# The memory's lines move to GpSimd in twelve steps beside the attention jobs, and the maxima run 0.6 jobs ahead

### What is the reference?

```python
def exterior(p1, p2):
    parts = jnp.stack([p1[..., i] * p2[..., j] - p1[..., j] * p2[..., i] for i, j in _PAIRS4], axis=-1)
    n = jnp.maximum(jnp.linalg.norm(parts, axis=-1, keepdims=True), 1e-12)
    return parts / n
...
scores = jnp.where(upper[None, None], -jnp.inf, scores)
attn = jax.nn.softmax(scores, axis=-1)
seq_out = jnp.einsum('bhts,bhsd->bhtd', attn, v).transpose(0, 2, 1, 3).reshape(B, T, D)
...
write_lines = exterior(w1, w2)
read_lines = exterior(r1, r2)
jw = jnp.einsum('bthi,ij->bthj', write_lines, _J6)
inc = jnp.einsum('bthi,bshi->bhts', read_lines, jw)
w = jnp.tril(DECAY ** (pos[:, None] - pos[None, :]), -1)
mem_score = jnp.einsum('bhts,ts->bht', inc * inc, w)
mem_val = x @ memv_w + memv_b
gate = jax.nn.sigmoid(x @ memg_w + memg_b)
gated = jax.nn.sigmoid(mem_score.transpose(0, 2, 1) * mem_scale[None, None, :]) * gate
gated = gated.mean(axis=-1, keepdims=True)
return (seq_out + gated * mem_val) @ out_w + out_b
```

### Which lines change?

`memory()` is gone on all three engines. GpSimd now computes written and read lines, scales both and makes all eight groups of pair products, in twelve steps that are events of the schedule: step s comes behind the split of job s-1 (steps 7, 9 and 10 are empty). VectorE keeps the two sums of squares, the bound and the reciprocals, now for both kinds of line at once and at 2.4 and 2.7 jobs; ScalarE takes the roots at 2.5. The memory's tiles start at 3.7 jobs and follow each other every 0.73 jobs. The maxima run 0.6 jobs ahead (0.45 before) and the turned rows 0.35 (0.2 before). The intermediate products of the read lines move to the tile AOT.

```diff
+LINE_STEPS = 12
+MEM_START, MEM_STEP = 3.7, 0.73
...
-        self.lead, self.rows_lead = {"causal": (0.45, 0.2), "full": (0.3, 0.15)}.get(kind, (1.4, 0.85))
+        self.lead, self.rows_lead = {"causal": (0.6, 0.35), "full": (0.3, 0.15)}.get(kind, (1.4, 0.85))
...
-            if self.kind == "causal":
-                if i > last and i == last + 1 or j and c == 1 and i <= last:
-                    put(at, 0, "mem_sums", j - 1, 0)
-                if c in (self.H // 2, self.H - 2) and i <= last:
-                    put(at, 0, "mem_write" if c == self.H // 2 else "mem_read", j, 0)
...
+        if self.kind == "causal":
+            for step in range(LINE_STEPS):
+                put(step - 1 - self.lead, 2, "lines", step, 0)
+            for at, what in ((2.4, "norms"), (2.5, "roots"), (2.7, "rnorms")):
+                put(at, 2, what, 0, 0)
+            for t in range(NT):
+                for m, what in enumerate(("mem_write", "mem_read", "mem_sums")):
+                    put(MEM_START + MEM_STEP * (t + m / 3), 0, what, t, 0)
         return self.with_norms([event for *_, event in sorted(timed)])
...
-        prods_read = [a[:, 0:3 * NT * HEADS] for a in (PT_own, OT_both)]
-        norm = sb("norm", [P, NT, HEADS])
-        rnorm = [sb(f"rnorm_{k}", [P, NT, HEADS]) for k in range(2)]
+        prods_read = [AOT[:, k * 3 * NT * HEADS:(k + 1) * 3 * NT * HEADS] for k in range(2)]
+        norm = sb("norm", [P, 2, NT, HEADS])
+        rnorm = sb("rnorm", [P, 2, NT, HEADS])
...
+        sq_read = LX_all[:, 0:n_line].rearrange("p (t h c) -> p t h c", t=NT, h=HEADS)
...
-            def memory():
-
-                pool.wait_ge(pts_ready, NT + 2)
-                pool.tensor_tensor(gates[:, :, :], mem_tok[:, :, DIM:MEM_W], mem_bias[:, DIM:MEM_W].unsqueeze(1)
-                                   .broadcast_to([P, NT, HEADS]), ALU.add).then_inc(sig_in, 1)
+            def write_lines(first, stop):
+
                 prods = [p[:, :, :] for p in prod]
                 x, y = pts[:, :, 3, :, :], pts[:, :, 0, :, :]
-                for c in range(LINE):
+                for c in range(first, stop):
                     a, b = PAIRS[c]
                     if c in (1, 4):
                         a, b = b, a
...
                     link(pool.tensor_tensor(prods[1], x[:, :, :, b], y[:, :, :, a], ALU.mult))
                     link(pool.tensor_tensor(Lw[:, :, :, PLACE[LINE - 1 - c]], prods[0], prods[1], ALU.subtract))
 
-                pool.tensor_tensor(sq[:, :, :, :], Lw[:, :, :, :], Lw[:, :, :, :], ALU.mult).then_inc(sq_ready, 1)
-
-                link(pool.tensor_tensor(memval, memval, mem_bias[:, 0:DIM].unsqueeze(1).broadcast_to([P, NT, DIM]), ALU.add))
-                pool.wait_ge(rnorm_ready, 1)
-                for half in range(2):
-                    ins = scale_lines(pool, Lw, 0, half)
-                link(ins)
+            def read_lines(first, stop):
+
+                for apart, k, at in GROUPS[first:stop]:
+                    one, other, ins = line_products(pool, 1, 2, apart, k, prods_read)
+                    link(ins)
+                    link(pool.tensor_tensor(Lr[:, :, :, at:at + k], one, other, ALU.subtract))
+
+            def memory_step(step):
+
+                if step == 0:
+
+                    pool.wait_ge(pts_ready, NT + 2)
+                    pool.tensor_tensor(gates[:, :, :], mem_tok[:, :, DIM:MEM_W], mem_bias[:, DIM:MEM_W].unsqueeze(1)
+                                       .broadcast_to([P, NT, HEADS]), ALU.add).then_inc(sig_in, 1)
+                    write_lines(0, 2)
+                elif step == 1:
+                    write_lines(2, 5)
+                elif step == 2:
+                    write_lines(5, LINE)
+                    pool.tensor_tensor(sq[:, :, :, :], Lw[:, :, :, :], Lw[:, :, :, :], ALU.mult).then_inc(sq_ready, 1)
+                    read_lines(0, 1)
+                elif step == 3:
+                    read_lines(1, len(GROUPS))
+                    pool.tensor_tensor(sq_read[:, :, :, :], Lr[:, :, :, :], Lr[:, :, :, :], ALU.mult).then_inc(sq_ready, 1)
+                elif step == 4:
+                    link(pool.tensor_tensor(memval, memval, mem_bias[:, 0:DIM].unsqueeze(1).broadcast_to([P, NT, DIM]), ALU.add))
+
+                    pool.wait_ge(rnorm_ready, 1)
+                if step in (4, 5):
+                    scale_lines(pool, Lw, 0, step - 4)
+                    link(scale_lines(pool, Lr, 1, step - 4))
+                    pair_products(pool, Lw, phiW[step - 4], step - 4).then_inc(phiw_ready, 1)
+                    pair_products(pool, Lr, phiR[step - 4], step - 4).then_inc(phir_ready, 1)
+                elif step == 6:
+                    for at in range(2, NT // 4):
+                        pair_products(pool, Lw, phiW[at], at).then_inc(phiw_ready, 1)
+                elif step in (8, 11):
+                    at = 2 if step == 8 else 3
+
+                    pool.wait_ge(mem_ready, 3 * (4 * (at - 1) - 1) + 2)
+                    pair_products(pool, Lr, phiR[at % 2], at).then_inc(phir_ready, 1)
 
...
-                    if what == "job" and mode is CAUSAL and j < NT // 4:
-                        pair_products(pool, Lw, phiW[j], j).then_inc(phiw_ready, 1)
+                    if what == "lines":
+                        memory_step(j)
...
+                    elif what == "roots":
+
+                        act.wait_ge(norm_in, 1)
+                        act.activation(norm[:, :, :, :], norm[:, :, :, :], ACT.Sqrt).then_inc(norm_out, 1)
...
-            def memory():
...
-                    if what == "job" and mode is CAUSAL and j in (1, 4, 8):
-                        g = (1, 4, 8).index(j) + 1
-                        pair_products(dve, Lr, phiR[g % 2], g).then_inc(phir_ready, 1)
+                    if what == "norms":
+
+                        dve.wait_ge(sq_ready, 2)
+                        for which, squares in enumerate((sq, sq_read)):
+                            ins = dve.tensor_reduce(norm[:, which].rearrange("p t h -> p (t h)"),
+                                                    squares[:, :, :, :].rearrange("p t h c -> p (t h) c"), AX_X, ALU.add)
+                        link(ins)
+                        dve.tensor_scalar(norm[:, :, :, :], norm[:, :, :, :], 1e-24, None, ALU.max).then_inc(norm_in, 1)
+                    elif what == "rnorms":
+
+                        dve.wait_ge(norm_out, 1)
+                        dve.reciprocal(rnorm[:, :, :, :], norm[:, :, :, :]).then_inc(rnorm_ready, 1)
...
-            def memory():
-
-
-                dve.wait_ge(pts_ready, NT + 2)
-                for apart, k, at in GROUPS:
-                    first, second, ins = line_products(dve, 1, 2, apart, k, prods_read)
-                    link(ins)
-                    link(dve.tensor_tensor(Lr[:, :, :, at:at + k], first, second, ALU.subtract))
-                sq_read = LX_all[:, 0:n_line].rearrange("p (t h c) -> p t h c", t=NT, h=HEADS)
-                link(dve.tensor_tensor(sq_read[:, :, :, :], Lr[:, :, :, :], Lr[:, :, :, :], ALU.mult))
-
-                for m, (squares, which) in enumerate(((sq_read, 1), (sq, 0))):
-                    if which == 0:
-
-                        dve.wait_ge(sq_ready, 1)
-                    link(dve.tensor_reduce(norm[:, :, :].rearrange("p t h -> p (t h)"),
-                                           squares[:, :, :, :].rearrange("p t h c -> p (t h) c"), AX_X, ALU.add))
-                    dve.tensor_scalar(norm[:, :, :], norm[:, :, :], 1e-24, None, ALU.max).then_inc(norm_in, 1)
-
-                    dve.wait_ge(norm_out, m + 1)
-                    recip = dve.reciprocal(rnorm[which][:, :, :], norm[:, :, :])
-                    if which == 0:
-                        recip.then_inc(rnorm_ready, 1)
-                        dve.wait_ge(rnorm_ready, 1)
-                    else:
-                        link(recip)
-                for half in range(2):
-                    ins = scale_lines(dve, Lr, 1, half)
-                link(ins)
-                pair_products(dve, Lr, phiR[0], 0).then_inc(phir_ready, 1)
```

More of the change, by code:

```diff
@@ L602, in scale_lines @@
             lines = dst[:, ts, :, :].rearrange("p t h c -> p (t h) c")
-            return engine.tensor_tensor(lines, lines, rnorm[which][:, ts, :].rearrange("p t h -> p (t h)").unsqueeze(2)
+            return engine.tensor_tensor(lines, lines, rnorm[:, which, ts, :].rearrange("p t h -> p (t h)").unsqueeze(2)
                                         .broadcast_to([P, TB * HEADS, LINE]), ALU.mult)
@@ L871, in _ @@
                     add_out_bias(arg, len(quads(arg.normed)))
-                    if arg is CAUSAL:
-                        memory()
                     attention(arg)
@@ L1521, in out_proj, with memory_gate @@
                     act.sem_inc(aot_ready, 1)
-            def memory():
+            def memory_gate():
                 act.wait_ge(sig_in, 1)
                 act.activation(gates[:, :, :], gates[:, :, :], ACT.Sigmoid).then_inc(sig_out, 1)
```

### Where does the old version spend its time?

One profiled execution on the slowest core, in us unless ns is written; L12 is line 12 of the kernel. 1 busy time (PEld: TensorE's weight loads), 2 busy tenths in 40 slices (PEclk: granted clock), 3 DMA queues, 4 the chain that ended last, 5 costly groups with the idle time before them and its releaser, 6 DMA issues.

```text
span 1385.4 us, 26547 instructions; the slowest of 8 cores (1373.3 to 1385.4 us)
## 1 busy us (share of the span) xinstructions
PE 1141.7 (82%) x11087; PEld 770.0 (56%) x11087; DVE 757.1 (55%) x1565; ACT 628.1 (45%) x863; POOL 126.4 (9%) x295
## 2 busy tenths in 40 slices
PE   4999999804898898896999479999889984963877
PEld 4999999401444444445899212223379982641457
DVE  5332222668887877736422588888052234744843
ACT  3343444512555555552444137777743430431663
POOL 3000000183210000000000200000000001101100
PEclk9999999855999999986999759999879996985879
DMA  6000000110211111001010121100101104203113
GB/s 137 21 16 16 17 23 1 18 18 13 26 25 22 25 24 23 13 2 39 24 38 24 20 29 16 22 13 2 32 24 31 47 8 128 65 3 83 39 39 103
DMA packets 46585, 44.01 MB, mean 32 GB/s; under 512 B 8865, under 2 KB 32514, under 8 KB 46466
## 3 DMA queue, kind: packets, MB, share of 16 engines
q1 hardware_dynamic: 46466, 42.32, 14.2%
HBM read 26.04 MB, written 5.44 MB: 23 GB/s over the span
## 4 chain that ended last, share of the span: by engine, by line
PE 59%; DVE 21%; DMA 6%; SPq 5%; ACT 4%; issue 3%; POOL 2%; DVEq 0%; ACTq 0%
PE pO L1001 17%; PE banks L988 14%; DVE negmax L1877 13%; PE pO L1203 6%; PE banks L1168 4%; DMA QS<-max_rows 4%; PE banks L1146 3%; PE pO L1217 2%; SPq L664 2%; PE banks L1126 1%; PE pO L900 1%; SPq L713 1%; DVE W L1894 1%; DVE XN L1602 1%; PE banks L929 1%
## 5 line engine op out<-in xcount | busy, mean ns | idle before, releaser
L1877 DVE TENSOR_REDUCE negmax<-banks 128x2 f32<-128x1024 f32 (+4 forms) x384 | 398.7, 1066 | 126.5 <-PE banks L1146 71.4
L1424 ACT ACTIVATE hidden<-banks,bias 128x512 f32<-128x512 f32 (+1 forms) x300 | 189.8, 662 | 259.6 <-PE banks L988 259.4
L1001 PEld LDWEIGHTS pO<-W,hidden 128*128 128x128 f32 x2256 | 263.3, 193 | 4.8
L1001 PE MATMUL pO<-W,hidden 128*128 128x128 f32 x2256 | 264.2, 276 | 0.0
L1742 DVE SCALAR_TENSOR_TENSOR X<-pO,coef,X 128x128 f32<-128x128 f32 x282 | 79.9, 345 | 311.3 <-PE pO L1001 311.2
L988 PE MATMUL banks<-XS,W1S 128*128 128x512 f32 (+1 forms) x900 | 222.0, 398 | 7.0 <-DVE W1S L1769 4.2
L1499 ACT ACTIVATE XN<-banks 128x1024 f32<-128x1024 f32 x160 | 163.4, 1025 | 104.3 <-PE banks L1126 69.6
L1146 PE MATMUL banks<-KS,QS 48*128 48x512 bf16 x704 | 136.8, 394 | 88.7 <-DVE negmax L1877 57.8
L988 PEld LDWEIGHTS banks<-XS,W1S 128*128 128x128 f32 x900 | 164.6, 198 | 39.9 <-DVE W1S L1769 5.4
L1168 PE MATMUL banks<-QS,KS 51*128 51x512 bf16 (+3 forms) x768 | 124.9, 357 | 41.1 <-DMA QS<-max_rows 23.2
L1146 PEld LDWEIGHTS banks<-KS,QS 48*128 48x128 bf16 x704 | 34.5, 95 | 196.9 <-issue 106.0
(11 more groups left out here) (233 smaller groups left out, 984.7 us busy)
## 6 DMA issues: line engine op xcount, KB each, us to landing
W<-in_L_ffn_W_dram SPq DMA_DIRECT2D x64, 256.0 KB, 3.1
k_stack_dram<-Kp SPq DMA_DIRECT2D x12, 272.0 KB, 3.7
KS<-k_stack_dram SPq DMA_DIRECT2D x28, 102.0 KB
KS<-Kp SPq DMA_DIRECT2D x52, 51.0 KB
QS<-Qp SPq DMA_DIRECT2D x50, 48.0 KB
KS<-Kp SPq DMA_DIRECT2D x52, 34.0 KB
QS<-Qp SPq DMA_DIRECT2D x50, 32.0 KB
q_stack_dram<-Qp SPq DMA_DIRECT2D x6, 256.0 KB, 3.3
```

Source lines behind the costliest of these rows:

```text
L1001: ins = pe.matmul(y[:, r * P:(r + 1) * P], hidden[u % 2][:, c, r * P:(r + 1) * P], W2[k][:, c, :], start=(c == 0), stop=(c == FC - 1))
L1424: act.activation(hidden[u % 2][:, c, 0:w], pU[c][:, 0:w], ACT.Gelu, bias=bias1[k][:, c:c + 1]).then_inc(gelu_done, 1)
L1877: dve.tensor_reduce(dst, src, AX_X, ALU.max, negate=True).then_inc(a_free, 1)
```

### How fast was the old version?

| what | value |
|---|---|
| time, median of 3 runs | 1389.63 us (1386.49 to 1504.79) |
| the profiled execution's own time | 1387.23 us |
| its span, slowest core (core 0) | 1385.4 us |
| spans of the 8 cores | 1373.3 to 1385.4 us |
| PE / DVE / ACT / POOL busy | 82% / 55% / 45% / 9% |
| mean granted clock of TensorE, core 0 | 0.894 |
| chain that ended last, by engine | PE 59%, DVE 21%, DMA 6% |

### What happened to the run time?

Change in run time: -3.7%.

The kernel took 1339.38 us (median of 4 runs, 1333.86 to 1379.29) against 1390.99 us before (median of 4 in the same comparison). The ratio to before is 0.9626, with a 95% interval of 0.9558 to 0.9695: faster by 3.7%. Every ratio in this document leaves out executions in which a die was disturbed (of the last two kernels in the table of experiments, three and two of five); that is why a median and a ratio do not always agree.

A forecast was written before the change was run, and what follows sets the result against it. It took VectorE's work on memory's lines to delay the first maxima, and VectorE's maxima to pace much of each job. -40.5 - 7 - 5.9 + 12, about -41 us, with the end -44, gave 1346 us, range 1330 to 1362.

The forecast's parts named there:

- GpSimd beside VectorE: Strongest counter-case, first six attention jobs: slowed GpSimd steps overrun, TensorE waits some 7 us each; 1388 us, no separate chance.
- The norms inside a job: Third attention job: VectorE gets both norms and the reciprocals, costing about 8 us by their durations ahead of the jobs.
- ScalarE's two table loads: Attention jobs: two table loads on ScalarE, counted within the 12 us given back.
- late splits: Attention jobs: GpSimd's heavy steps, 13 to 16 us each, may hold up a split once or twice; within the 12 us.
- The pair products off VectorE: Attention jobs: three groups of pair products, 5.9 us, go from VectorE to GpSimd.
- The leads: Some 14 attention jobs: rows 0.35 jobs ahead take 7 us off TensorE's 15.3 us wait for the turned rows' DMA.
- The denser tiles: Memory tiles within the attention's jobs: they shift work between jobs and add none.
- The tail: End of the attention: the last memory tile no longer runs behind the last job, moving the sum from -41 to -44 us.
- the head: Start of causal attention: first maxima start at about 281 us instead of waiting for memory's lines, about 40.5 us off.
- 12 given back: Attention jobs: cost of VectorE's norms and reciprocals, ScalarE's two table loads and splits held up by GpSimd, 12 us.

The follow-up runs named there:

- the last two kernels in the table of experiments: Kernel after with only the turned rows' lead back at 0.2 jobs, 1408.07 us, and with only the maxima's lead back at 0.45, 1361.53 us.

### Why was the prediction right, and which terms were mis-sized?

The main cause of the gain is the wait that stood ahead of the attention's jobs. Before, VectorE worked on the memory's lines with GpSimd and ScalarE before it reduced its first maxima, and TensorE, its three pairs of banks full, stood for 42.05 us; after, for 1.03 us, and the first maxima came 40.3 us earlier on core 0 (281.67 us instead of 321.93). Put back alone, by computing the lines ahead of the jobs on GpSimd and letting the first maxima wait for them, the wait was 39.87 us and the kernel took 1380.6 us instead of 1339.4, a ratio to before of 0.991 instead of 0.963. The forecast had this term at 40.5 us, and it measured 39 to 42.

**GpSimd beside VectorE.** It was feared as the way to no gain: steps of 13 to 16 us that overrun their job and hold up the maxima's split. No split waited for GpSimd; behind its heaviest step it still waited 1.28 us for VectorE. The first four steps took 7.1 to 11.8 us, the heaviest 13.9 us of work. With the first four taken out of the jobs, a core at the same clocks ran its first three jobs in 36.26, 14.69 and 23.18 us, against 36.80, 14.69 and 23.19 with them in, so beside the jobs they cost half a microsecond at most. Their 256-element products took 1.14 us each beside the maxima, where the same products before, beside VectorE's own products from SBUF, had taken up to 1.85 us. One of GpSimd's operations does lie in the way: its addition of 128x2048 elements holds up VectorE's bound of the norms, which takes 2.52 us beside it and 0.43 us without it, so some 2 of VectorE's 9.1 us for the norms below are a wait for GpSimd; what they cost the job was not measured apart.

**The norms inside a job.** Forecast as 8 us by their durations: the job that holds them lasted 23.19 us against 14.69 for the one ahead of it, 8.5 us, and against 14.69 for the same job in a kernel with late tiles and without norms in it. VectorE was busy with them for 9.1 us; next to nothing of that is hidden, since the job waits for VectorE's maxima (5.58 us of TensorE in one piece, and a granted clock of 0.85 over the job). For ScalarE's two table loads, 1.28 us each, and for late splits another 4 us were counted. No split was late, and behind the second load TensorE waited 1.02 us for ScalarE, which is within the 8.5.

**The pair products off VectorE, too large.** Counted as 5.9 us. Against the kernel with the same leads and tiles but the products on VectorE, two of the three jobs that had them are shorter by 1.2 and 0.6 us, and the first job by 2.8, at a granted clock of 0.72 against 0.67; so they gave 1.8 to 4.6 us.

**The leads, mis-sized.** The step counted 7 us for the turned rows' DMA wait of 15.3 us. With the new leads alone the kernel before took 15.7 us less by the ratio, and its attention 12.7 us less: 0.67 us in each job (16.98 against 17.65), and on core 0 7.3 us in the last two jobs, which ran at a granted clock of 1.00 against 0.85 and 0.80; some 4 of the 7.3 go with that clock. TensorE's 15.3 us of waiting for the DMA all but vanished (0.3 us), yet most of it came back as waits for VectorE, which the step had allowed for. In the new kernel the leads are worth more still: with both put back it took 24 us more, with the rows' lead alone put back some 20, with the maxima's lead alone some 16. Among cores with a mean granted clock of 0.905 or more the medians of the span are 1348.3, 1342.8 and 1343.2 us against 1328.8 for the new kernel, a loss of 19.5, 14.0 and 14.4 us. So the two don't add up, and most of the loss is not clock: with the short rows' lead TensorE waits 13.7 us for the DMA, with the short maxima's lead 13.4 us for the maxima, and either wait goes with most of the loss. The lower clock adds to it: with the rows' lead put back, cores at about 0.8 in the first jobs took 7 to 9 us more for the first six jobs than cores of the same execution at 1.00, and the slowest core gives the time.

**The denser tiles, wrong.** The step said that they shift work between jobs and add none. With the new leads and the tiles late and dense, but the lines where they were before, the attention took 294.9 us against 287.9 with the new leads alone: 7.0 us lost in the medians of one execution each, and 4 us by the ratios of the whole times, whose intervals overlap. At full clock a job takes 14.7 us without a tile and 17.0 with one; the first three jobs behind the first gained 5.4 us, but the ten jobs behind them, with a tile every 0.73 jobs, lost 13.0 (about 1 us of both is a group of products that moved from the one stretch to the other). The tail, from which a few us were hoped, gave 0.6. Most of the late start is forced by the move: the first group of products is ready at 356.7 us, when job 3 begins. So these 4 to 7 us and the norms' 8.5 are its price.

**The sum.** The forecast was 1346 us, and the kernel took 1339.4. Forecast: 44 us, of it 40.5 for the head, 7 for the leads, 5.9 for the products off VectorE, about 3 at the end, less 12 given back. Measured: 52 us between the two medians. By the medians of one profiled execution of each kernel, the attention's own part was -12.7 (leads), +7.0 (tiles) and +1.3 (lines beside the jobs: norms against products saved and a first job that is shorter by some 3 us), -4.4 in sum; the head start gave 41.6. Of the rest, 5 us between the medians of the cores lie behind the attention, in code that the change does not touch; that stretch ran from 750 to 758 us over the cores after and from 754 to 761 before, and no run here isolates a cause for it. The head was right. The gain of the leads and the loss of the tiles, both too small in the forecast, nearly cancelled, and so did the products, counted too high, and the norms with their 12 us; that the sum came out so near is luck in these terms.

**What stays open.** Why the clock settles at 0.81 in the first jobs is not shown. It is not the DMA wait: the kernel before waited 18 us for it in its attention and ran its first jobs at 1.00; with both old leads in the new kernel it was 7 to 8 us, and all 8 cores stood at 0.81; with the maxima's lead alone put back there was none in the row, and all 8 did too. Nor is it the old leads alone: with the lines put back ahead of the jobs and the new leads kept, 4 of 8 cores stood at 0.81. Why a memory tile costs more where the tiles are denser (ten jobs took 183.6 us against 170.6) was not taken apart either.

### What carries over to other kernels?

Look for the place where an engine that paces a stage does other work before its first turn in it: here 42 us of TensorE's idle stood in one row, and moving the work to an idle engine in pieces, each behind the hand-over that this engine owes the others, gave nearly all of it back. Moving it is not free: what must stay on the pacing engine (the norms) cost nearly its full duration, 8.5 us for 9.1 of VectorE's time, and work that starts late must be packed denser, which cost more here than it saved. Look also at which long operation of the helping engine stands beside the work that stays: here one addition of 4.51 us on GpSimd stretched a bound of 0.43 us on VectorE to 2.52. Try the leads of a software pipeline first and alone, both of a pair together: here each of the two, left short, lost 14 us of the 19.5 that both lost at a like clock.

### What did the runs show of the hardware?

A third level of the granted clock. Whole stretches of 10 us stood at 0.81, between the two levels of 1.2 and 2.4 GHz that show as 0.50 and 1.00, in the first jobs of the profiled execution with both old leads, on all 8 cores. The Trainium skill, "TensorE: Matmul & The Clock Gate", section "Seeing it yourself", states such a level of 13/16 (0.8125) as a limit on peak current that takes the whole die. The level agrees with these rows. The reach does not: with the turned rows 0.2 jobs ahead, cores 2 and 3 had 0.81 in their second job while cores 0 and 1 of the same die had 1.00, and with the lines computed ahead of the jobs it was the other way round, cores 0 and 1 at 0.81 and 2 and 3 at 1.00. The measurement decides: in these two executions the level came to pairs of cores.

In these traces GpSimd's speed depends on what VectorE does, not on how busy it is. On GpSimd's timeline before, the first of these products ran beside VectorE's products of two tiles in SBUF, the second while VectorE waited, but for its first 0.3 us; the third is from after, beside maxima reduced from PSUM without a gap:

```profile
281.50 1.85 POOL L818 TENSOR_TENSOR prod<-hidden 128x256 f32<-128x256 f32 x1
...
299.00 1.14 POOL L818 TENSOR_TENSOR prod<-hidden 128x256 f32<-128x256 f32 x1
```

```profile
282.06 1.15 POOL L823 TENSOR_TENSOR prod<-hidden 128x256 f32<-128x256 f32 x1
```

The Trainium skill, "SBUF — State Buffer", section "SBUF: two separate sides", says that GpSimd and VectorE share one pair of ports, and that a VectorE operation holds it against GpSimd when it has two inputs in SBUF or runs in a 2-port mode. The traces agree: 1.85 us beside such operations, 1.15 beside the reductions, which read one input from PSUM. The same pair of engines shows it the other way round: VectorE's bound of the norms, one input of 128x512 in SBUF, took 2.52 us where GpSimd's addition of 128x2048 had started 2.28 us ahead of it and ran until 0.29 us before its end, and 0.43 us where GpSimd did nothing beside it.
